# Fetching the turned squares one round later, with three scratch places in HBM instead of two

**Profile.** One profiled execution on the slowest core, in us unless ns is written; L12 is line 12 of the kernel. 1 busy time (PEld: TensorE's weight loads), 2 busy tenths in 40 slices (PEclk: granted clock), 3 DMA queues, 4 the chain that ended last, 5 costly groups with the idle time before them and its releaser, 6 DMA issues.

```text
span 1171.7 us, 37772 instructions
## 1 busy us (share of the span) xinstructions
PE 1107.9 (95%) x12288; PEld 1028.0 (88%) x12288; DVE 1058.0 (90%) x4228; ACT 894.7 (76%) x3845; POOL 828.1 (71%) x1161
## 2 busy tenths in 40 slices
PE   5799999999999999999999999999999999999965
PEld 5799989989989899899998898898998988988964
DVE  3899989989999999999999899999999998998981
ACT  3788877877878778788787787787887877877770
POOL 4577776867777777777776777776777776776751
PEclk9999999999999999999999999999999999999996
DMA  5377676777776777777777677677776776777675
GB/s 177 100 225 230 222 226 214 237 229 236 243 243 218 251 231 232 248 239 241 230 241 244 215 234 254 212 232 257 229 247 224 227 247 225 223 231 232 215 225 168
DMA packets 149539, 265.28 MB, mean 226 GB/s; under 512 B 16480, under 2 KB 132960, under 8 KB 149344
## 3 DMA queue, kind: packets, MB, share of 16 engines
q1 hardware_dynamic: 149344, 262.87, 69.9%
HBM read 136.97 MB, written 125.83 MB: 224 GB/s over the span
## 4 chain that ended last, share of the span: by engine, by line
PE 92%; issue 3%; DVE 2%; ACT 1%; DMA 1%; POOL 1%; SPq 0%; POOLq 0%; DVEq 0%; ACTq 0%
PE ps_turn L357 69%; PE ps_scores L405 9%; PE ps_turn L420 9%; PE ps_turn L370 5%; DVE scores L595 1%; ACT probs L505 1%; DMA x_in<-in_x 1%; POOL probs L286 0%; DVE out_rows L644 0%; DVE o_lo L634 0%; ACT o_hi L517 0%; DVE turned L612 0%; SPq L182 0%; DVE max_abs L604 0%; SPq L225 0%
## 5 line engine op out<-in xcount | busy, mean ns | idle before, releaser
L505 ACT ACTIVATE probs<-scores,minus_max 128x128 f32<-128x128 f32 x1536 | 601.8, 397 | 87.3 <-DVE minus_max L595 87.3
L286 POOL TENSOR_TENSOR probs<-probs,factor 128x512 f32<-128x512 f32 x384 | 389.0, 1041 | 302.7 <-DVE factor L627 302.7
L595 DVE CUSTOM_DVE_ANT_0 scores<-ps_scores,adj_in 128x128 f32<-128x128 f32 x1536 | 333.8, 286 | 5.6 <-PE ps_scores L405 5.6
L505 ACT ACTIVATION_READ_ACCUMULATOR probs<-scores,minus_max 128x1 f32 x1536 | 299.5, 195 | 0.0
L612 DVE STREAM_TRANSPOSE turned<-probs 128x1536 f32<-128x1536 f32 x128 | 226.6, 1770 | 2.4 <-POOL probs L286 2.4
L604 DVE TENSOR_REDUCE max_abs<-scores 128x12 f32<-128x1536 f32 x128 | 221.9, 1733 | 0.0
L357 PE MATMUL ps_turn<-h_hi,w_k_hi 128*128 128x256 f32 x576 | 167.4, 291 | 4.9 <-DVE h_lo L582 4.9
L357 PE MATMUL ps_turn<-h_hi,w_q_hi 128*128 128x256 f32 x576 | 167.9, 291 | 3.8 <-DVE h_lo L582 3.8
L357 PE MATMUL ps_turn<-h_hi,w_q_lo 128*128 128x256 f32 x576 | 163.1, 283 | 0.0
L357 PE MATMUL ps_turn<-h_lo,w_q_hi 128*128 128x256 f32 x576 | 163.1, 283 | 0.0
L357 PE MATMUL ps_turn<-h_hi,w_k_lo 128*128 128x256 f32 x576 | 162.6, 282 | 0.0
(11 more groups left out here) (50 smaller groups left out, 2505.2 us busy)
## 6 DMA issues: line engine op xcount, KB each, us to landing
aside<-turned SPq DMA_DIRECT2D x512, 192.0 KB, 4.6
attn_t<-aside SPq DMA_DIRECT2D x128, 768.0 KB, 5.3
x_in<-in_x SPq DMA_DIRECT2D x128, 192.0 KB, 5.2
out_rows_dram<-out_rows SPq DMA_DIRECT2D x128, 192.0 KB, 5.2
adj_in<-in_adj SPq DMA_DIRECT2D x128, 64.0 KB, 5.2
w_q<-in_L_gnn_Wq SPq DMA_DIRECT2D x1, 576.0 KB, 5.2
w_k<-in_L_gnn_Wk SPq DMA_DIRECT2D x1, 576.0 KB, 7.2
w_v<-in_L_gnn_Wv SPq DMA_DIRECT2D x1, 576.0 KB, 8.2
```

The costliest lines, as they stand in the source:

```text
L286: nc.gpsimd.tensor_tensor(probs[:, b, of, :], probs[:, b, of, :], factor[:, b, of].unsqueeze(2).to_broadcast([128, quads, nodes]), ALU.mul ...
L505: last = nc.scalar.activation(probs[:, b, h, :], scores[:, b, h // quads, h % quads, :], ACT.Exp, scale=-1.0, bias=minus_max[:, b, h // qu ...
L595: last = nc.vector.tensor_tensor_reduce(out=scores[:, graph % 2, t, j, :], in0=ps_scores[j][:, t * nodes:(t + 1) * nodes], in1=adj_in[:, p ...
```

**Old kernel.**

| | before |
|---|---|
| time, median of 3 runs | 1177.25 us (1173.43 to 1177.69) |
| profiled execution, own time | 1173.45 us |
| its span | 1171.7 us |
| PE busy | 1107.9 us (95%) |
| DVE busy | 1058.0 us (90%) |
| ACT busy | 894.7 us (76%) |
| POOL busy | 828.1 us (71%) |
| chain that ended last | PE 92%, issue 3%, DVE 2%, ACT 1%, DMA 1%, POOL 1% |
| DMA queue q1, share of 16 engines | 69.9% |
| puts `aside<-turned` | x512, median 4.6 us to landing |
| fetch `attn_t<-aside` | x128, median 5.3 us to landing |

**Task.**

```python
def _layernorm(x, axis=-1, eps=1e-05):
    m = jnp.mean(x, axis=axis, keepdims=True)
    v = jnp.var(x, axis=axis, keepdims=True)
    return (x - m) / jnp.sqrt(v + eps)
...
        q = (x @ Wq.T).reshape(B, N, NUM_HEADS, HEAD)
        k = (x @ Wk.T).reshape(B, N, NUM_HEADS, HEAD)
        v = (x @ Wv.T + bv).reshape(B, N, NUM_HEADS, HEAD)
        a = jnp.einsum('bnhd,bmhd->bhnm', q, k) * SCALE + encoding_bias[:, None, :, :]
        pad_mask = jnp.all(a == 0, axis=-1)
        a = jnp.where(pad_mask[..., None], -jnp.inf, a)
        a = jax.nn.softmax(a, axis=-1)
        a = jnp.nan_to_num(a)
        o = jnp.einsum('bhnm,bmhd->bnhd', a, v).reshape(B, N, HIDDEN)
        return o @ Wo.T + bo
    h = jnp.maximum(_layernorm(x, axis=-1), 0.0)
    x = x + _L0_gnn_ref(h, adj, L0_gnn_Wq, L0_gnn_Wk, L0_gnn_Wv, L0_gnn_bv, L0_gnn_Wo, L0_gnn_bo)
    return x
```

**Patch.** SP's step s now fetches graph s-3 where it fetched graph s-2. `aside` has three places instead of two, with a semaphore each. A put waits until the fetch that read its place three graphs earlier has landed, and DVE's transpose waits, as before, until the puts of two graphs earlier have landed. Buffers in SBUF, sizes and the number of transfers stay as they are.

```diff
+ASIDE_RING = 3
...
-                 for n in range(2)]
+                 for n in range(ASIDE_RING)]
...
-        s_aside = [sem(f"s_aside{s}") for s in range(2)]
+        s_aside = [sem(f"s_aside{s}") for s in range(ASIDE_RING)]
...
             def put_aside(graph):
-                b = graph % 2
+                place = graph % ASIDE_RING
                 sp.wait_ge(s_turned, graph + 1)
 
-                wait(sp, s_moved[b], DMA * (graph // 2))
-                places = aside[b].rearrange("(j a) (i f) -> i a j f", j=squares, i=squares)
+                if there(graph - ASIDE_RING):
+                    sp.wait_ge(s_moved[(graph - ASIDE_RING) % 2], landed(graph - ASIDE_RING, 2))
+                places = aside[place].rearrange("(j a) (i f) -> i a j f", j=squares, i=squares)
                 for i in range(squares):
-                    sp.dma_start(places[i], turned[i * SQUARE:(i + 1) * SQUARE, b, :, :, :].rearrange(
-                        "a j h n -> a j (h n)")).then_inc(s_aside[b], DMA)
+                    sp.dma_start(places[i], turned[i * SQUARE:(i + 1) * SQUARE, graph % 2, :, :, :].rearrange(
+                        "a j h n -> a j (h n)")).then_inc(s_aside[place], DMA)
 
             def fetch(graph):
                 b = graph % 2
-                sp.wait_ge(s_aside[b], squares * landed(graph, 2))
+                place = graph % ASIDE_RING
+                sp.wait_ge(s_aside[place], squares * landed(graph, ASIDE_RING))
 
                 wait(sp, s_av, graph - 1)
                 sp.dma_start(attn_t[:, b, :, :, :].rearrange("p i h n -> p (i h n)"),
-                             aside[b]).then_inc(s_moved[b], DMA)
+                             aside[place]).then_inc(s_moved[b], DMA)
 
             def step(s):
-                if there(s - 2):
-                    fetch(s - 2)
+                if there(s - 3):
+                    fetch(s - 3)
                 if there(s + 3):
                     load_adj(s + 3)
...
-                wait(dve, s_aside[b], squares * DMA * (graph // 2))
+                if there(graph - 2):
+                    dve.wait_ge(s_aside[(graph - 2) % ASIDE_RING], squares * landed(graph - 2, ASIDE_RING))
```

**Forecast.** SP's own loop, 8.57 us with 3.59 us waiting for puts, was taken to make PE wait; 1177 - 24 (rounds) + 3 (last fetch) + 3 (landing variation) = 1159 us, range 1149 to 1184.

**After the run.** Run time went down by 1.0%.

| | before | after |
|---|---|---|
| time, median of 4 runs | 1176.28 us (1173.43 to 1177.69) | 1164.4 us (1163.34 to 1164.64) |
| ratio after/before | | 0.990, 95% interval [0.9879, 0.9921] |
| profiled execution, own time | 1173.45 us | 1164.64 us |
| its span | 1171.7 us | 1162.8 us |

The changed kernel is 1.0% faster, 12 us; the forecast was 18 us, in a range that holds the result. Run again on another chip it gave 1165.82 us against 1173.77, a ratio of 0.9937 [0.9907, 0.9967].

A forecast was written before the change was run, and what follows sets the result against it.

The forecast's parts named there:

- Some variation in landings may leave a few us: In the rounds: varying landing times of the fetches keep part of the gain away, 3 us added to the sum.
- way to a slower kernel: At SP's store: its wait delays puts and fetch, two rounds stretch by 1.1 us, about 1220 us; chance of slower 0.16.
- the tail: At the end: the last fetch comes one SP round later, behind a store awaiting an output, 3 us more.

**Why the prediction was right, and its gain too large.**

The gain is real and has the cause that was forecast, but it is 12 us (8.9 between the two profiled spans) and not 18. The range ran up to 1184 us and would have held a kernel with no gain too, so that the result lies in it says little for the sum.

- **Right: what bounded the kernel, and that the change opens it.** The prediction said that SyncE (SP) ran in a loop of its own, as long as a round, since it stood 3.6 us a round waiting for its puts to land before it could fetch, and that TensorE (PE) waited whenever that loop ran long. Taking that wait out of the loop is the main cause of the gain: an undisturbed round takes 8.48 us, the rounds over 8.6 us, called late here, fell from 34 of 91 to 23 of 92, and in every late round, before and after, PE began to attend 0.09 us after the fetch had landed. With the fetch put back to its old round and the three places kept, the wait returned (3.6 us a round) and the time was that of before, ratio 1.0014 [0.998, 1.0047].
- **Shown besides: the third place is needed.** The prediction didn't say what it was for. With the later fetch but two places, puts waited in 54 rounds out of some 90, 0.9 us each, for the fetch issued just before them, and the kernel was 0.5% slower than before, ratio 1.0049 [1.0009, 1.009]. The Trainium skill, "DMA: Bandwidth & Descriptors", section "Rules for kernel authors", wants the completion of a write awaited before the read that depends on it is issued; the change keeps that wait and moves the read to where the wait is already met: after the change the trace lists no wait of SP for its puts. No run here leaves the wait out, so the rule itself isn't tested.
- **Right: what SP would wait for instead.** The prediction named the store's wait for VectorE's (DVE's) output row. It took 451.9 us in all, as much as the 457.1 us for the puts before.
- **Wrong, the step that failed: "Some variation in landings may leave a few us".** The sum took 24 us out of the rounds and gave 3 back. Measured between the first and the last transpose, 127 rounds fell by only 6.4 us, from 1102.3 to 1095.9, while 127 rounds at the undisturbed 8.48 us would take 1077: 19 us of lateness stayed, not 3. The reason is the mechanism that the prediction kept as its way to a slower kernel. The store's wait moves the first put to 8.07 us after PE begins to attend; the fetch lands 8.69 us later, 16.76 us in all, and PE wants it after two rounds, 16.96. With 0.2 us to spare in the median, 23 of 92 rounds were late. The lateness that stayed is three quarters of what there was (19 of 25 us), and not the forecast way to 1220 us: there the fetch was to land 10.1 us after the first put, with 3.1 us to issue the puts and 7 for the fetch, and it landed after 8.69, as the puts were issued in 2.0 us and the fetch took 6.4 in the median.
- **Shown: without that wait most of the rest of the gain arrives.** With the store moved one SP round later the first put left 0.9 us earlier, 8 of 92 rounds were late, the mean round was 8.53 us, and the kernel took 1148.8 us, ratio 0.9795 [0.9727, 0.9862].
- **Not as I first thought: it isn't the fetch's own moment of issue.** I expected a fetch issued later to cost 16 us or more. Placed behind the load of adj, 1.35 us later, it gave 0.981 [0.9752, 0.9869] of the time before on one chip and 0.9851 [0.9809, 0.9892] on another; held back 1.7 us by a wait, with nothing issued in between, 0.9865 [0.9819, 0.991]. In all of these it landed 6.4 to 6.6 us after the last put was issued, as in the changed kernel. So up to 1.7 us behind the puts it is they that set the landing, and the path to PE's attend runs output row, store, load of x, puts, landing. The Trainium skill, "DMA: Bandwidth & Descriptors", section "Queues, rings and completion order", says that each DMA engine consumes descriptors in ring order, while a later one may finish its write before an earlier one. No trace here shows which write finished first; it shows that the fetch doesn't wait for the puts ahead of it to land, since its first packet starts 1.2 us before they have. That the shared engines are what makes the earlier fetch take longer is argued and not shown.
- **Wrong in sign, small: the tail.** It was priced at 3 us more, for the last fetch behind a store that waits. From the last transpose to the end the kernel took 25.9 us instead of 27.2. SP used to lag behind DVE: its last fetch left 13.9 us after the last transpose began (1158.39 - 1144.47), and now it leaves 9.6 us after (1146.45 - 1136.86).
- **Open.** Why the load of adj ahead of the fetch gains 10 us or so over the changed kernel (1156.02 against 1165.82 us on one chip; the mean round 8.60 against 8.70 us), while the fetch lands only 0.1 to 0.2 us earlier in the median; letting nothing follow the fetch for 4.3 us didn't bring its landing forward (6.5 us). With a median slack of 0.2 us small shifts turn many rounds, but this is argued and not shown. Also the 1.2 us in the head of the two spans.

**What to carry to other kernels.**

When one engine issues all transfers in a fixed order, its waits form a loop; taking one out makes it run ahead to the next wait in program order, so look there before counting the gain. Here the wait for landed puts was replaced by an equal one for an output row, and moving that store back one round was worth about as much again (0.9795 of the time before, against 0.990). To judge such a change, add up one path from the start of a round: the wait before the first transfer, the issue of the transfers, and the landing of the last (here 8.07 + 8.69 = 16.76 us). Hold that against the rounds of lead that the consumer gives (here two, 16.96 us). Where only tenths of a microsecond are left, the spread of the landings decides how much of the gain arrives.

**What the runs showed that I had not expected.**

A fetch of 768 KB issued 0.1 us behind four puts of 192 KB takes 1.24 us to issue (0.34 with a quiet queue) and 6.5 us to land. Issued 1.7 us later it takes 4.6 us, and lands no later. Overlap seems to cost engine time too: the same 262.87 MB held the DMA engines for 69.9% of the span before, 74.5% after the change and 79.2% with the store moved back too. As the spans shrink, that is 819, 866 and 907 us. The fetch's median rose from 5.3 to 6.4 and 6.6 us. With the three places but the fetch where it was, so without that overlap, the share was 69.8%. And the list of waits can name a releaser that was done long before: a wait built on such an entry held nothing back.
